# Casts of the three-way bf16 splits gathered on ScalarE in two attention preparations

**Profiler page.** One profiled execution on the slowest core, in us unless ns is written; L12 is line 12 of the kernel. 1 busy time (PEld: TensorE's weight loads), 2 busy tenths in 40 slices (PEclk: granted clock), 3 DMA queues, 4 the chain that ended last, 5 costly groups with the idle time before them and its releaser, 6 DMA issues. The chain is left out here.

```text
span 2151.1 us, 43345 instructions
## 1 busy us (share of the span) xinstructions
PE 1741.6 (81%) x17443; PEld 992.5 (46%) x17443; DVE 1443.6 (67%) x2804; ACT 1034.5 (48%) x1918; POOL 162.3 (8%) x143
## 2 busy tenths in 40 slices
PE   4535689999997499974689999999685788886998
PEld 2414344444443366652245545555452444444665
DVE  5788556656663677787987788760348888734666
ACT  4223256646664222231487788788220566572221
POOL 0000002101212200031000000000222000000000
PEclk9767889999998599976799999999786799996999
DMA  1000000000000000028000000000108100000001
GB/s 39 1 0 0 29 1 1 1 1 1 1 1 1 8 16 21 18 85 177 1 2 2 2 2 2 2 2 3 37 28 197 21 2 2 2 2 8 22 18 31
DMA packets 32101, 42.60 MB, mean 20 GB/s; under 512 B 3876, under 2 KB 23608, under 8 KB 31800
## 3 DMA queue, kind: packets, MB, share of 16 engines
q1 hardware_dynamic: 31928, 40.13, 7.5%
HBM read 26.49 MB, written 13.63 MB: 19 GB/s over the span
## 5 line engine op out<-in xcount | busy, mean ns | idle before, releaser
L2562 DVE TENSOR_REDUCE blm_tops<-psum 128x16 f32<-128x1024 f32 x256 | 301.6, 1220 | 50.9 <-PE psum L2328 50.2
L2482 ACT ACTIVATE blm_e<-psum 128x512 f32<-128x512 f32 x512 | 271.1, 603 | 34.7 <-PE psum L2358 34.0
L982 ACT ACTIVATE wide_e<-psum,wide_minus_top 128x1024 f32<-128x1024 f32 x128 | 143.2, 1119 | 135.2 <-DVE wide_minus_top L1070 135.2
L1865 ACT ACTIVATE cau_e<-psum 128x512 f32<-128x512 f32 (+1 forms) x320 | 160.5, 555 | 85.4 <-PE psum L1772 61.7
L1896 DVE TENSOR_REDUCE cau_tops<-psum 128x2 f32<-128x1024 f32 (+1 forms) x192 | 174.0, 953 | 22.8 <-PE psum L1744 11.6
L1070 DVE TENSOR_REDUCE wide_minus_top<-psum 128x1 f32<-128x1024 f32 x128 | 150.8, 1220 | 54.8 <-PE psum L886 54.8
L439 DVE SCALAR_TENSOR_TENSOR x_res<-psum,moe_comb,x_res 128x128 f32<-128x128 f32 x528 | 148.6, 345 | 37.1 <-PE psum L382 35.9
L886 PE MATMUL psum<-wide_kt,wide_qt 64*128 64x512 f32 x512 | 153.7, 658 | 23.8 <-ACT wide_e L982 13.2
L382 PEld LDWEIGHTS psum<-moe_w,moe_prod 128*128 128x128 f32 x1056 | 138.6, 192 | 62.4 <-issue 62.1
L1075 DVE COPY wide_et<-psum 128x512 f32<-128x512 f32 x128 | 88.5, 692 | 91.8 <-PE psum L902 88.4
L392 PE MATMUL psum<-x_norm_t,moe_w 128*128 128x512 f32 x264 | 138.1, 606 | 9.5 <-DMA moe_w<-in_l3f_weights_dram 8.7
(11 more groups left out here) (349 smaller groups left out, 2909.2 us busy)
## 6 DMA issues: line engine op xcount, KB each, us to landing
moe_w<-in_l1f_weights_dram SPq DMA_DIRECT2D x17, 193.5 KB, 2.3
rows_blk<-blk_ut SPq DMA_DIRECT2D x8, 384.0 KB, 5.0
rows_rot<-rot_parts SPq DMA_DIRECT2D x8, 384.0 KB, 4.7
moe_w<-in_l3f_weights_dram SPq DMA_DIRECT2D x16, 192.0 KB, 2.3
rows_blk<-blk_ut SPq DMA_DIRECT2D x8, 256.0 KB, 4.9
blk_q_stack<-rows_blk SPq DMA_DIRECT2D x8, 256.0 KB, 9.3
blk_k_stack<-rows_blk SPq DMA_DIRECT2D x8, 256.0 KB, 11.9
rows_rot<-rot_parts SPq DMA_DIRECT2D x8, 256.0 KB, 4.9
```

The lines of the kernel that those rows point to most:

```text
L982: act.activation(e[h][:, :, :], score_ps(T, h), ACT.Exp, bias=minus_top[:, T, h:h + 1], accum_out=l[:, T, h:h + 1]).then_inc(exp_ready, 1)
L1865: act.activation(out[:, 0:width], second_ps[(unit + h) % 3][:, 0:width], ACT.Exp, scale=SCALE).then_inc(exp_done, 1)
L2482: act.activation(out, shared("exp", n, x, h), ACT.Exp, scale=SCALE).then_inc(exp_done, 1)
L2562: dve.tensor_reduce(tops[:, 2 * p:2 * p + 2, t, lo // BLK:(lo + BANK) // BLK], src.rearrange("p h (b j) -> p h b j", j=BLK), AX.X, ALU.max ...
```

**Old kernel.**

| | us |
|---|---|
| median of 3 runs | 2154.8 (2152.25 to 2159.75) |
| profiled execution, its own time | 2152.91 |
| its span | 2151.1 |
| TensorE busy | 1741.6 (81%) |
| VectorE busy | 1443.6 (67%) |
| ScalarE busy | 1034.5 (48%) |
| GpSimd busy | 162.3 (8%) |

**Reference program.**

```python
# layer 2: D = 8, BS = 64, blocks whose mean score is at or below 0.01 are masked
q, k, v = (split_heads(x @ w) for w in (wq, wk, wv))
q_mean, k_mean = (a.reshape(B, NH, S // BS, BS, D).mean(3) for a in (q, k))
# layer 3
q, k = _apply_rope(q, cos, sin), _apply_rope(k, cos, sin)   # q, k, v with biases
scores = q @ k.T                                             # per head, causal softmax, @ v
```

**Modification.** In both preparations ScalarE does all six casts of a chunk, VectorE the two subtractions of q and GpSimd those of k. In layer 3 VectorE rotates the next chunk's q before it takes the second remainder of this one. In layer 2 the means' sums stand around the first subtraction, the diagonal's product is written over its own input, and the copy of `hot` moves from the head of ScalarE's program to behind its last cast. Beside that only the branches of `narrow_prepare` for layer 2, which no one called, are dropped. SyncE's program of layer 2 is the same text as before. First layer 3:

```diff
+def take_rest(eng, rest, src, part, step, at):
+
+    eng.wait_ge(step, at)
+    eng.tensor_tensor(rest, src, part, ALU.subtract).then_inc(step, 1)
...
         def _(act):
-            act.wait_ge(cleared, all_cleared)
...
-                        act.copy(full[k][:, :], c.bank(2 * k)).then_inc(full_ready, 1)
+            def cast(k, g, i):
+
+                if g < 0:
+                    return
+                if i == 0:
+                    act.wait_ge(full_ready, 2 * g + k + 1)
+                    wait_from(act, written[k][g % 2], 16 * len(PRODUCT_RUNS) * (g // 2))
+                wait_from(act, split[k], 5 * g + 2 * i)
+                act.copy(parts[k][g % 2][:, i, :], full[k][:, :] if i == 0 else rest[k][:, :]).then_inc(split[k], 1)
+
+            def copy_v(g):
                 act.wait_ge(projected, 3 * g + 3)
...
+                tokens = slice(g * TPC * HEADS * VDH, (g + 1) * TPC * HEADS * VDH)
+                act.copy(v[:, tokens].rearrange("p (t h d) -> p t h d", t=TPC, h=HEADS)[:, :, :, 0:DH],
+                         c.bank(4).rearrange("p (t h d) -> p t h d", t=TPC, h=HEADS)).then_inc(v_ready, 1)
+
+            for g in range(CHUNKS + 1):
+                cast(0, g - 1, 1)
+                cast(1, g - 1, 1)
+                cast(1, g - 1, 2)
+                cast(0, g - 1, 2)
+                if g < CHUNKS:
+                    cast(0, g, 0)
+                    copy_v(g)
+                    cast(1, g, 0)
...
         def _(dve):
...
+            def rope(k, g):
+                n = 2 * g + k
+                pos = slice(g % 2 * BANK, (g % 2 + 1) * BANK)
+                dve.wait_ge(projected, 3 * g + k + 1)
+                wait_from(dve, rope_step, 3 * n)
+                if g:
+                    dve.wait_ge(split[k], 5 * (g - 1) + 2)
+                dve.scalar_tensor_tensor(full[k][:, :], c.bank(2 * k), bias[:, 2 * k:2 * k + 1], cos[:, pos],
+                                         ALU.add, ALU.mult).then_inc(rope_step, 1)
+                dve.scalar_tensor_tensor(turned_part[:, :], c.bank(2 * k + 1), bias[:, 2 * k + 1:2 * k + 2],
+                                         sin[:, pos], ALU.add, ALU.mult).then_inc(rope_step, 1)
+                dve.wait_ge(rope_step, 3 * n + 2)
+                dve.tensor_tensor(full[k][:, :], full[k][:, :], turned_part[:, :], ALU.add).then_inc(rope_step, 1)
+                dve.wait_ge(rope_step, 3 * n + 3)
+                dve.sem_inc(full_ready, 1)
+
+            def first_rest(g):
+                take_rest(dve, rest[0][:, :], full[0][:, :], parts[0][g % 2][:, 0, :], split[0], 5 * g + 1)
+
+            def second_rest(g):
+                take_rest(dve, rest[0][:, :], rest[0][:, :], parts[0][g % 2][:, 1, :], split[0], 5 * g + 3)
...
             for g in range(CHUNKS):
...
-                        dve.wait_ge(projected, 3 * g + k + 1)
-                        wait_from(dve, rope_step, 3 * n)
-                        wait_from(dve, split[k], 5 * g)
...
-                dve.wait_ge(full_ready, 2 * g + 1)
-                wait_from(dve, written[0][s], 16 * len(PRODUCT_RUNS) * b)
-                split_in_three(dve, [parts[0][s][:, k, :] for k in range(3)], rest[0][:, :], full[0][:, :], split[0], 5 * g)
...
+                rope(0, g)
+                if g:
+                    second_rest(g - 1)
+                rope(1, g)
+                first_rest(g)
+            second_rest(CHUNKS - 1)
...
         @block.gpsimd
...
             pool.memset(q_stack[:, :, :].rearrange("p n i -> p (n i)").bitcast(F32), 0.0).then_inc(cleared, 1)
             for g in range(CHUNKS):
-                pool.wait_ge(full_ready, 2 * g + 2)
-                wait_from(pool, written[1][g % 2], 16 * len(PRODUCT_RUNS) * (g // 2))
-                split_in_three(pool, [parts[1][g % 2][:, k, :] for k in range(3)], rest[1][:, :], full[1][:, :],
-                               split[1], 5 * g)
+                part = parts[1][g % 2]
+                take_rest(pool, rest[1][:, :], full[1][:, :], part[:, 0, :], split[1], 5 * g + 1)
+                take_rest(pool, rest[1][:, :], rest[1][:, :], part[:, 1, :], split[1], 5 * g + 3)
```

Then layer 2:

```diff
-            act.copy(hot[:, :], consts[:, :]).then_inc(cleared, 1)
+            def copy_full(k, g):
+                act.wait_ge(projected, 3 * g + k + 1)
+                if g:
+                    act.wait_ge(split[k], 5 * (g - 1) + 2)
+                    act.wait_ge(sums_ready, 2 * (g - 1) + k + 1)
+                act.copy(full[k][:, :], c.bank(2 * k)).then_inc(full_ready, 1)
+
+            def cast(k, g, i):
+
+                if i == 0:
+                    act.wait_ge(full_ready, 2 * g + k + 1)
+                    wait_from(act, written[k][g % 2], 16 * len(PRODUCT_RUNS) * (g // 2))
+                wait_from(act, split[k], 5 * g + 2 * i)
+                act.copy(parts[k][g % 2][:, i, :], full[k][:, :] if i == 0 else rest[k][:, :]).then_inc(split[k], 1)
+
             for g in range(CHUNKS):
-                for k in range(2):
-                    act.wait_ge(projected, 3 * g + k + 1)
-                    wait_from(act, split[k], 5 * g)
-                    wait_from(act, sums_ready, 2 * (g - 1) + k + 1)
-                    act.copy(full[k][:, :], c.bank(2 * k)).then_inc(full_ready, 1)
+                copy_full(0, g)
+                cast(0, g, 0)
+                if g:
+                    cast(1, g - 1, 2)
+                copy_full(1, g)
+                cast(1, g, 0)
                 act.wait_ge(projected, 3 * g + 3)
-                wait_from(act, diag_step, 2 * (g - 1) + 1)
+                wait_from(act, diag_step, 2 * g)
                 act.copy(q_tok[:, :], c.bank(6)).then_inc(tok_ready, 1)
+                cast(0, g, 1)
                 values = c.bank(4).rearrange("p (t h d) -> p t h d", t=TPC, h=HEADS)
                 tokens = slice(g * TPC * HEADS * BVDH, (g + 1) * TPC * HEADS * BVDH)
                 out = v[:, tokens].rearrange("p (t h d) -> p t h d", t=TPC, h=HEADS)
@@ -2067,8 +2018,12 @@
                     rows = slice(s * BLK, (s + 1) * BLK)
                     op = act.copy(out[rows, :, :, s * DH:(s + 1) * DH], values[rows])
                 op.then_inc(v_ready, 1)
+                cast(1, g, 1)
+                cast(0, g, 2)
                 if g == 2:
                     copy_masks(0)
+            cast(1, CHUNKS - 1, 2)
+            act.copy(hot[:, :], consts[:, :]).then_inc(cleared, 1)
             copy_masks(1)
...
             for g in range(CHUNKS):
                 b, s = g // 2, g % 2
-                dve.wait_ge(full_ready, 2 * g + 1)
-                wait_from(dve, written[0][s], 16 * len(PRODUCT_RUNS) * b)
-                split_in_three(dve, [parts[0][s][:, k, :] for k in range(3)], rest[0][:, :], full[0][:, :], split[0], 5 * g)
-                dve.wait_ge(full_ready, 2 * g + 2)
                 wait_from(dve, mask_done, b)
                 for k in range(2):
+                    dve.wait_ge(full_ready, 2 * g + k + 1)
                     out = sums[:, k, s * NBLK // 2:(s + 1) * NBLK // 2]
                     dve.tensor_reduce(out, full[k][:, :].rearrange("p (b i) -> p b i", i=BLK), AX.X,
                                       ALU.add).then_inc(sums_ready, 1)
+                    if k == 0:
+                        take_rest(dve, rest[0][:, :], full[0][:, :], parts[0][s][:, 0, :], split[0], 5 * g + 1)
...
                 dve.wait_ge(tok_ready, g + 1)
-                dve.wait_ge(split[0], 5 * g + 5)
-                dve.tensor_tensor(rest[0][:, :], c.bank(7), q_tok[:, :], ALU.mult).then_inc(diag_step, 1)
+                dve.tensor_tensor(q_tok[:, :], c.bank(7), q_tok[:, :], ALU.mult).then_inc(diag_step, 1)
+                take_rest(dve, rest[0][:, :], rest[0][:, :], parts[0][s][:, 1, :], split[0], 5 * g + 3)
                 dve.wait_ge(diag_step, 2 * g + 1)
                 dve.tensor_reduce(diag[:, b, s * TPC:(s + 1) * TPC, :],
-                                  rest[0][:, :].rearrange("p (t h d) -> p t h d", t=TPC, h=HEADS), AX.X,
+                                  q_tok[:, :].rearrange("p (t h d) -> p t h d", t=TPC, h=HEADS), AX.X,
                                   ALU.add).then_inc(diag_step, 1)
                 if s:
                     mask_values(b)
...
             for g in range(CHUNKS):
-                pool.wait_ge(full_ready, 2 * g + 2)
-                wait_from(pool, written[1][g % 2], 16 * len(PRODUCT_RUNS) * (g // 2))
-                split_in_three(pool, [parts[1][g % 2][:, k, :] for k in range(3)], rest[1][:, :], full[1][:, :],
-                               split[1], 5 * g)
+                part = parts[1][g % 2]
+                take_rest(pool, rest[1][:, :], full[1][:, :], part[:, 0, :], split[1], 5 * g + 1)
+                take_rest(pool, rest[1][:, :], rest[1][:, :], part[:, 1, :], split[1], 5 * g + 3)
```

(101 more changed lines are left out.)

**Forecast.** The prediction took the first load and the transfers behind it, not the arithmetic, to set when each attention starts: layer 2 +13 us, layer 3 -2.3 us, about +10.5 us, giving 2165 us, range 2157 to 2172.

**After the run.** The edit hardly moved the run time (+0.47%).

| | before | after |
|---|---|---|
| median, us | 2154.8 (2152.25 to 2159.75) | 2165.31 (2164.75 to 2167.9) |
| profiled execution, its own time, us | 2152.91 | 2165.11 |
| its span, us | 2151.1 | 2163.2 |
| VectorE, ScalarE, GpSimd busy, us | 1443.6, 1034.5, 162.3 | 1415.2, 1061.8, 142.7 |

The ratio is 1.0047, with a 95% interval of 1.0031 to 1.0062: the kernel became slower, by about 10.5 us.

What follows compares the result with a forecast made beforehand.

Steps and rivals of the forecast that it cites:

- the 24 more casts: Layer 2, ScalarE's chunk loop: added casts of about 0.6 us each, with the loop's values put to end at 977 to 981.
- that term: Layer 2: the loads wait for the moved copy of hot, start 12 to 15.5 us late, attention likewise; likeliest +13 us.
- The stretch behind the loads: Layer 2, first load to attention: 23.2 us, nearly all transfers, taken to move as a whole with the first load.
- 969.47: Layer 2: time at which the prediction took SyncE's loads to be ready, before their wait for the moved copy of hot.
- The forecast sum: Whole kernel: 13 us lost in layer 2 less 2.3 us gained in layer 3, about +10.5 us, 2165 us.
- the mechanism: Layer 3: loads and attention follow chunk 1, about 2.3 us earlier, though the arithmetic ends some 8 us earlier.
- the projections pace the chunks: Layer 3's preparation: TensorE's projections now set the pace of the chunks, with chunk 1 expected about 2.3 us earlier.

**Why the prediction was right: one wait took 17 us, the rest gave back a few.**

**The main cause: SyncE's loads waited for a copy that they do not need.** SyncE waits for three increments of one semaphore before it lays out the rows of the first batch element in layer 2. One of the three comes from ScalarE's copy of the table `hot`, which the change moved from the head of ScalarE's program behind the last cast. The loads do not touch `hot`; the first instruction that reads it in the old kernel starts at 1051.3 us, 59 us into the attention. SyncE's program was not touched, yet its wait grew by 16.9 us. With that one line moved in the old kernel the time rose from 2154.67 to 2169.86 us; with the new kernel's count taken away, all else as changed, it fell from 2165.31 to 2149.62 us. The first has none of the new casts on ScalarE and is the slower, the second has all of them and is the quicker, so the 24 more casts are not what cost.

**The size of that term.** The prediction put the end of ScalarE's chunk loop, its copies of the last chunk's values, at 977 to 981 us, three casts and a wait for GpSimd at 3 us and `hot` at 2.0, and so the loads at 981 to 985, 12 to 15.5 us late, +13 us for layer 2. The values ended at 976.8, the casts with their wait took 3.2 us, `hot` 2.0, the loads began at 982.01. The preparation itself had begun 0.9 us earlier than in the old kernel; counted from its first memset the loads came 13.42 us later and the attention 13.56 us.

**The stretch behind the loads moves as a whole.** From the first load to the attention were 23.21 us before, 23.35 after, 22.98 with `hot` not counted and 23.07 with it at the head again, though the loads began anywhere from 23.1 to 41.0 us into the preparation. The reason is that this stretch is transfers. Two rows of the windows of the changed kernel, and behind them one of the old kernel (span of time, its length, busy us of TensorE, its weight loads, VectorE, ScalarE and GpSimd with counts, granted clock, DMA share, GB/s):

```profile
941.00:982.00 41.00, 27.93 (x144) 19.83 (x144) 22.61 (x34) 29.79 (x61) 17.33 (x10) 0.79 0.22 78
982.00:1004.70 22.70, 1.22 (x8) 0.69 (x8) 0.00 (x0) 2.91 (x16) 0.00 (x0) 0.50 1.01 197
...
969.40:992.00 22.60, 9.25 (x71) 6.86 (x69) 12.27 (x20) 10.31 (x40) 7.21 (x8) 0.78 1.00 200
```

Behind the first load the DMA engines are busy throughout (share 1.01, at 197 GB/s) and the compute engines almost stand still: TensorE is busy 1.22 us and ScalarE 2.91, VectorE and GpSimd not at all. Ahead of it, while everyone computes, the DMA share is 0.22. Before, the same stretch also had a DMA share of 1.00 at 200 GB/s, but VectorE was busy 12.27 us and GpSimd 7.21 us under it, with the end of chunk 2 and all of chunk 3. The late loads undid that overlap.

**What the prediction did not price.** It took 969.47, the old time of the first load, as the time at which the loads would have been ready. They were ready about 3.5 us earlier, counted from the memset: 24.1 us into the preparation instead of 27.57. With `hot` put back at the head the attention of layer 2 indeed came 3.60 us earlier than in the old kernel, and the whole kernel ran 5.1 us faster than it (2149.54 against 2154.67, ratio 0.9976, 0.9965 to 0.9988). The forecast sum is not touched by this, since `hot` came later than either time, but the change had a gain in layer 2 that the wait hid. So the 16.9 us of the wait are not the loss: about 3.5 of them only took this gain back.

**Layer 3: the mechanism held, the term was small and its size unsteady.** The prediction said 2.3 us from an earlier end of chunk 1 and so an earlier first load, though the arithmetic would end 8 us earlier. The arithmetic ended 9.3 us earlier, the load came 1.77 and the attention 1.33 us earlier. The load hangs on chunk 1 as predicted: it began 6.1 us after the end of chunk 1's split before (1619.71 to 1625.79) and 6.1 us after it in the changed kernel (1630.64 to 1636.74). With layer 3 changed alone load and attention came 2.89 and 2.75 us earlier, and with `hot` not counted, the same code in layer 3, 4.20 and 3.01.

What differs between these profiles is TensorE at the start of the stage. In the changed kernel the first two pairs of projections of 128x512 took 2.05 and 1.91 us (1.2 GHz), the third 1.69 and the fourth 1.02 (2.4 GHz), and the granted clock of the first 9 us was 0.74; with layer 3 alone it was 0.79, and with `hot` not counted all pairs took 1.02 to 1.10 us at a granted clock of 1.00. There the fourth pair ended 2.43 us earlier in the stage than in the changed kernel, and the first load came 2.43 us earlier. In all of them TensorE had idled 6.1 us shortly ahead of the stage; why the clock rose earlier in some was not tried. From the first load to the attention this stage took 15.94 to 17.13 us in the six profiles, so here the stretch moves less exactly as a whole than in layer 2. The prediction also had the projections pace the chunks. VectorE waited for them 2.06 us in chunk 1 and 0.49 in chunk 2, but not in chunk 3, so they pace only the first chunks.

**The sum.** 13.56 - 1.33 = 12.2 us by the traces, 12.1 us between the two profiled spans and 10.5 us between the medians, where 10.5 was forecast. Layer 2's loss was put 0.6 us too low and layer 3's gain 1.0 us too high. Both misses go the same way, and 13 less 2.3, which is 10.7, was rounded to 10.5: by the traces the forecast was 1.7 us low. That the medians differ by just the 10.5 us forecast is luck: the profiled execution of the old kernel was 1.9 us below its median and that of the changed one 0.2. This much the kernel varies anyway: from the start of layer 2's attention to the start of layer 3's preparation, where the code is the same, the six profiles had between 602.4 and 606.9 us.

**What to carry to other kernels.**

Before an instruction that increments a semaphore is moved, find every wait on that semaphore and what its count is made of: a wait for "three of anything" binds its consumer to the latest of the three, whether it needs it or not. Give such a by-product a semaphore of its own, or leave it where its engine idles anyway. Where a stage ends in transfers that keep the DMA engines busy, look for the time of its first transfer: arithmetic that ends earlier is worth about what it brings that transfer forward. Here the rest of the stage behind it was nearly a constant in layer 2 (22.98 to 23.38 us) and less so in layer 3 (15.94 to 17.13 us).

**What the runs showed of the hardware.**

VectorE's f32 subtraction of two SBUF tiles [128, 512] took 1.52 us in the old layer 3, where GpSimd ran the same chain beside it, and 0.69 us in six of the eight times in the new one. The difference is whom it meets. Rows of VectorE and GpSimd in the changed kernel's layer 3:

```profile
1618.32 1.15 POOL L1401 TENSOR_TENSOR prep_rot_rest<-prep_rot_full,rot_parts 128x512 f32<-128x512 f32 x1 [3.56 <-ACT rot_parts L1456]
1619.05 0.75 DVE L1483 SCALAR_TENSOR_TENSOR prep_rot_full<-psum,rot_l3a_bias,rot_l3a_cos 128x512 f32<-128x512 f32 x1 [2.06 <-PE psum L1436]
...
1620.20 1.15 POOL L1401 TENSOR_TENSOR prep_rot_rest<-prep_rot_rest,rot_parts 128x512 f32<-128x512 f32 x1 [0.73 <-ACT rot_parts L1456]
1620.49 1.40 DVE L1488 TENSOR_TENSOR prep_rot_full<-prep_rot_full,prep_rot_turned 128x512 f32<-128x512 f32 x1
...
1634.46 0.69 DVE L1488 TENSOR_TENSOR prep_rot_full<-prep_rot_full,prep_rot_turned 128x512 f32<-128x512 f32 x1
1634.71 1.45 POOL L1401 TENSOR_TENSOR prep_rot_rest<-prep_rot_rest,rot_parts 128x512 f32<-128x512 f32 x1 [0.73 <-ACT rot_parts L1456]
```

The rotation's multiplication, with one tensor from PSUM and one from SBUF, takes 0.75 us beside a subtraction of GpSimd as without one. The addition of two SBUF tiles, 0.69 us alone, takes 1.40 when it starts 0.29 us into one: it ends 0.54 us after GpSimd does. The Trainium skill, "SBUF — State Buffer", section "Who interferes with whom", says that a VectorE instruction with two SBUF inputs contends with a GpSimd instruction that reads SBUF, and that the later one blocks for the whole of the earlier. These rows agree: GpSimd's subtraction took 1.15 us in the first two cases, where it was there first, and 1.45 us in the third, where it started 0.25 us into VectorE's addition, which kept its 0.69 us.

Also not expected: in the old layer 2 VectorE's first cast took 4.91 us, where the next chunk's took 0.42:

```profile
942.30 6.98 POOL L2124 MEMSET blk_q_stack<- 128x8192 f32 x1
...
944.64 4.91 DVE L772 CAST blk_ut<-prep_blk_full 128x512 bf16<-128x512 f32 x1 [4.94 <-ACT prep_blk_full L2059]
...
956.59 0.42 DVE L772 CAST blk_ut<-prep_blk_full 128x512 bf16<-128x512 f32 x1
```

It ended 0.27 us after GpSimd's memset did (949.55 and 949.28). In the old kernel with the copy of `hot` moved, the cast started 1.40 us into that memset instead of 2.34, took 5.86 us and again ended 0.28 us after it. A subtraction of VectorE in the new kernel took 0.69 us under the same memset, and on ScalarE the cast takes 0.62 us at that place. Chunk 0's first store came 11.12 us after the first memset in the new kernel instead of 12.30; that this cast alone brought it forward was not tried.
